# GpSimd's queue in a mixture-of-experts block: the place of the scatters in the program, and weight requests paced six pieces back instead of three

### Which function is being tuned?

```python
def ffn(x):                                   # x: (tokens, 1024)
    gates = softmax(x @ Wg.T)                 # 16 experts
    scores, inds = top_k(gates, 2)
    scores = scores / sum(scores)
    h = silu(x @ We_gate[e].T) * (x @ We_up[e].T)        # hidden 512, for each chosen e
    y = sum over the two chosen e of scores * (h @ We_down[e].T)
    shared = silu(x @ Ws_gate.T) * (x @ Ws_up.T) @ Ws_down.T   # hidden 2048
    return y + sigmoid(x @ Wsg.T) * shared

x = x + 0.5 * ffn(layernorm(x))
x = x + linear_attention(layernorm(x))        # 16 heads
x = x + 0.5 * ffn(layernorm(x))
```

### What does the change do?

Two edits on GpSimd's queue. The scatter of tile k is taken from the end of the loop body of the unit after it, and is put at the head of the body of the next unit but one. And paced() waits, before piece m = 3k + c of the sequence of weight pieces, for the landing of piece m - 6 instead of m - 3.

```diff
             def paced(f, k, c):
-                m = 3 * k + c - 3
+                m = 3 * k + c - 6
                 if m >= 0:
                     e.wait_ge(s_w[(m // 3) % NSTR][m % 3], sw(f, m // 3))
...
             def ffn(f):
                 for n, (kind, a, b) in enumerate(UNITS):
                     i = f * N_G + G0[n]
+                    if n > 1 and UNITS[n - 2][0] == "R":
+                        scatter(f, UNITS[n - 2][1])
                     next_shared(f, n, 0)
                     next_shared(f, n, 1)
                     next_shared(f, n - 1, 2)
...
                         if k + NSTR < NR:
                             paced(f, k + NSTR, 2)
                             weights(f, k + NSTR, 2)
-                        scatter(f, k)
```

### Where does the old version spend its time?

How to read it: one execution, slowest core, us unless ns; L and a number is a source line. 1 busy time by engine, 2 the same in 40 slices (tenths; PEclk the granted TensorE clock), 3 DMA queues, 4 the chain that set the end, 5 groups by cost and what they waited for, 6 DMA issues and landing times.

```text
span 2008.2 us, 27116 instructions; the slowest of 8 cores (1914.7 to 2008.2 us)
## 1 busy us (share of the span) xinstructions
PE 1636.5 (81%) x8770; PEld 762.7 (38%) x8770; DVE 838.8 (42%) x1397; ACT 575.1 (29%) x796; POOL 520.7 (26%) x565
## 2 busy tenths in 40 slices
PE   2698978779796888689999869899986988777891
PEld 1344434334342443234444434344442433333340
DVE  2477323323322322765336545842423322223258
ACT  3511222223131222145545533022221222222210
POOL 1002344243444342000000000144334343434210
PEclk9799999989898998889999989999998999889896
DMA  9645777937346557841430014387795643736878
GB/s 249 129 65 105 150 161 160 181 106 149 72 87 138 116 113 164 214 171 36 84 64 11 27 37 95 74 170 158 162 194 123 138 103 77 145 74 118 161 220 332
DMA packets 89412, 257.79 MB, mean 128 GB/s; under 512 B 40120, under 2 KB 40120, under 8 KB 74944
## 3 DMA queue, kind: packets, MB, share of 16 engines
q0 software_dynamic: 70704, 197.33, 49.3%
q1 hardware_dynamic: 16272, 50.34, 7.0%
q10 hardware_dynamic: 2304, 8.39, 1.3%
HBM read 738.28 MB, written 67.11 MB: 401 GB/s over the span
## 4 chain that ended last, share of the span: by engine, by line
PE 55%; DMA 16%; DVE 8%; issue 7%; another core or an unknown queue 6%; ACT 4%; POOL 2%; ACTq 1%; DVEq 0%; POOLq 0%; SPq 0%
DMA wst<-We,wli 14%; PE pb L371 8%; PE pb L418 7%; PE pb L429 7%; PE pb L386 6%; PE pb L442 6%; PE pb L451 5%; PE pb L558 3%; PE pb L522 3%; PE pb L492 3%; DVE x_sb L1005 3%; PE pb L503 2%; ACT xgT L669 2%; PE pb L343 1%
## 5 line engine op out<-in xcount | busy, mean ns | idle before, releaser
L1005 DVE SCALAR_TENSOR_TENSOR x_sb<-pb,wts,x_sb 128x512 f32<-128x512 f32 x512 | 355.1, 745 | 249.0 <-PE pb L371 206.1
L1193 POOL DMA_INDIRECT wst<-We,wli x282 | 280.4, 994 | 646.7 <-DMA wst<-We,wli 358.4
L631 ACT ACTIVATE sg<-pb 128x512 bf16<-128x512 f32 x224 | 133.7, 597 | 621.1 <-PE pb L418 319.6
L442 PE MATMUL pb<-wst,xgT 128*128 128x512 bf16 x768 | 198.8, 405 | 116.8 <-ACT xgT L669 80.6
L371 PE MATMUL pb<-slab,hTs 128*128 128x512 bf16 x1024 | 258.5, 387 | 20.8 <-DVE x_sb L1005 12.6
L386 PE MATMUL pb<-wst,hT_r 128*128 128x512 bf16 x768 | 198.2, 405 | 79.4 <-DVE hT_r L1023 46.6
L418 PE MATMUL pb<-xnT,slab 128*128 128x512 bf16 x1024 | 249.5, 388 | 7.7 <-ACT xnT L610 3.9
L429 PE MATMUL pb<-xnT,slab 128*128 128x512 bf16 x1024 | 244.4, 382 | 2.2 <-DMA slab<-Ws 2.2
L1030 DVE TENSOR_TENSOR hTs<-sg,pb 128x512 bf16<-128x512 bf16 x128 | 87.8, 686 | 295.5 <-PE pb L429 267.3
L451 PE MATMUL pb<-wst,xgT 128*128 128x512 bf16 x768 | 186.7, 387 | 3.1 <-DMA wst<-We,wli 3.1
L641 ACT ACTIVATE y<-pb 128x512 f32<-128x512 f32 x192 | 114.3, 597 | 256.9 <-PE pb L386 233.6
(11 more groups left out here) (145 smaller groups left out, 1306.9 us busy)
## 6 DMA issues: line engine op xcount, KB each, us to landing
yp<-ypair SPq DMA_DIRECT2D x64, 512.0 KB, 7.4
slab<-Ws POOLq DMA_DIRECT2D x48, 512.0 KB, 11.1
x_sb<-x_in ACTq DMA_DIRECT2D x16, 512.0 KB, 20.2
xnd<-xn SPq DMA_DIRECT2D x32, 256.0 KB, 5.7
out<-x_sb SPq DMA_DIRECT2D x16, 512.0 KB, 6.7
wst<-We POOLq DMA_DIRECT2D x6, 1024.0 KB
wst<-We,wli POOLq DMA_INDIRECT x282
wk<-Wa POOLq DMA_DIRECT2D x1, 2048.0 KB, 15.9
```

The costliest lines, as they stand in the source:

```text
L442: m = e.matmul(pb[0][:, :], xgT[:, a % 2, kc, :], wst[a % NSTR][:, 0, kc * 512:(kc + 1) * 512], start=(kc == 0), stop=(kc == NC - 1))
L631: e.activation(sg[:, i % 2, :], pb[0][:, :], AF.Silu).then_inc(a_sg, 1)
L1005: e.scalar_tensor_tensor(xs, pb[2 + q % 4][:, :], wts[:, 2, t:t + 1], xs, op0=ALU.mult, op1=ALU.add).then_inc(d_ad, 1)
L1193: e.indirect_dma_start(out=wst[s][:, c, :], out_offset=None, in_=We[c][:, :], in_offset=bass.IndirectOffsetOnAxis(ap=wli[:, j:j + 1], axis=0),
```

### How fast was the old version?

| | |
|---|---|
| time, median of 3 | 1994.0 us (1993.15 to 2016.09) |
| profiled execution | 2010.0 us, span of its slowest core (core 1) 2008.2 us |
| spans of the 8 cores | 1914.7 to 2008.2 us; median of cores 0 to 3 1979.4, of cores 4 to 7 1928.9 |
| PE / DVE / ACT / POOL busy | 81% / 42% / 29% / 26% |
| mean granted TensorE clock, core 1 | 0.937 |
| chain that ended last | PE 55%, DMA 16% (of it the expert weights 14%), DVE 8%, issue 7%, another core or an unknown queue 6%, ACT 4%, POOL 2% |

### What happened to the run time?

Run time went down by 3.4%.

The kernel after took 1927.0 us (median of 4, 1916.5 to 1945.3). Beside runs of the kernel before it is faster by 3.4%: ratio 0.966, 95% interval 0.960 to 0.972. The forecast was 1978 us, range 1945 to 2004: the direction was right, the size (16 us, 0.8%) was a quarter of what came (67 us from 1994.0, 3.4%).

What follows compares the result with a forecast made beforehand. TensorE was taken to bound the kernel, except among expert tiles, where it comes to stand for weights. A third of its 57.6 us of weight waits, 19 us, was booked as 16: 1994 - 16 = 1978 us, range 1945 to 2004.

Steps and rivals of the forecast that it cites:

- The scatter half of the change does nothing: On GpSimd's queue: moving the scatter to the next body's head leaves the same instructions in the same order; no gain.
- GpSimd's waits for landings mostly go: GpSimd's 358.4 us of waits for pieces, up to 10 us each, mostly go or become waits for buffer-freeing matmuls.
- What is at stake is TensorE's waits for weights, 57.6 us: Among the expert tiles: TensorE waits for weights 29.4 + 28.2 = 57.6 us, the most directly at stake.
- While a request waits for the third piece back, two are queued behind it, so the engines stay full if those are real: Weight queue: two pieces stay behind the awaited one; if real, DMA engines stay full and earlier requests gain nothing.
- The stall near 515 us: DMA share 0.68 at 107 GB/s, GpSimd blocked 9.31 us: skipped pieces behind, queue dry, an earlier request would fill it.
- Where the DMA share is near 1 during a stall, nothing can be gained; so one stall in three, 19 us: Stalls around 395 and 620 us are bandwidth, no gain; one in three is recoverable, 57.6 / 3 = 19 us.
- The step from 19 us to the forecast's 16: TensorE loses less clock with fewer stalls, but bandwidth-bound next bursts lose some gain again; 16 us booked.
- Slower, if requests in flight on eight cores collide in memory: Bursts collide, pieces land later: half as much again on 57.6 us gives 2023 us; slower by over 2% chance 0.07.

### Why was the prediction right in direction and a quarter of the size?

The forecast was 16 us less, the measured gain 67 us. The main cause of the measured 3.4% (ratio 0.966, 0.960 to 0.972): at distance 3 (each weight request waits for the landing of the piece numbered 3 lower) the pacing often let the weight queue run empty, because the distance is counted in piece numbers and GpSimd issues the pieces in another order. Of 135 paced weight requests of a pass, 17 waited for the request issued directly before them and 34 had just one behind the awaited one. At distance 6 each has at least three. With distance 3 counted in the order of issue, and nothing else changed, the kernel was 2.6% faster than before. With all tiles loading their weights, where the expert weights are 54% of core 1's chain, that same edit took 2656 us to 2541, and distance 6 took it to 2531; the queue was dry for 125 us in the mean of the eight cores, then for 40, then never. In the kernel as it is the dry time went from 325 us to 280 by order of issue and to 261 at distance 6. The part of the gain beyond the 2.6% came with the greater distance; how is not shown.

- *The scatter half of the change does nothing.* Right. The end of one unit's body is followed directly by the head of the next; GpSimd's instructions are the same in the same order.
- *GpSimd's waits for landings mostly go.* Right: 358 us on core 1 became 106; 366 to 100 us in the mean of the eight cores. (The longest of them was 15.0 us, not 10.)
- *What is at stake is TensorE's waits for weights, 57.6 us.* Right as the first term, too small as a bound. The mean over eight cores fell by 40 us (68 to 28), the mean span by 68. Beside those waits TensorE's other waits fell by 16 us (10 of them for ScalarE) and its busy time by 12 us (1621 to 1609), as more matmuls ran at the high clock: 225 of core 1 took over 450 ns in the parts with paced requests before, 82 after. One core's waits were also taken for the whole: in the same trace of before they range from 39 to 111 us over the cores.
- *While a request waits for the third piece back, two are queued behind it, so the engines stay full if those are real.* Wrong, and this is the step that failed. It took the piece number for the order of issue. In the trace of before GpSimd issued one weight request at 485.95 us and the next at 502.85, after 14.58 us of waiting for the former to land. With every request real the queue was dry for 58 and 64 us in the two passes on core 1, and the wait distance was still worth 4.7%. The stall near 515 us, where the DMA share was 0.68, was laid to skipped pieces; there too the request at 521.39 us, the down weights of tile 25, waited 9.31 us for the one issued directly before it.
- *Where the DMA share is near 1 during a stall, nothing can be gained; so one stall in three, 19 us.* Mis-sized, through the step before: waits for weights fell by 59% (40 us of 68), not by a third (19 us of 57.6). A full queue during a stall does not show that the data could not have come earlier. In the trace of before, core 1 stood at 395 to 405 us with a share of 0.97, and from 328 to 338 us its share had been 0.47. That a piece of this very stall could have been moved into that time is argued, not shown. The step from 19 us to the forecast's 16 (some clock regained, some lost again to bandwidth) had no size worked out for either part.
- *Slower, if requests in flight on eight cores collide in memory.* Did not happen: with all tiles loading, the queue of core 1 moved 171 and 177 GB/s at distance 3 and 176 and 177 GB/s at distance 6.

Core 1 before, at the earlier of the two times named (busy PE, PEld, DVE, ACT, POOL; PEclk, DMA share, GB/s):

```profile
328.00:338.00 10.00, 7.05 (x41) 3.22 (x39) 4.53 (x7) 1.02 (x1) 6.14 (x7) 1.00 0.47 144
```

What stays open: with wait distances 4, 5 and 6 the cores of the slower die gained 33, 25 and 17 us in turn, those of the faster die 61, 20 and none. Why the gain falls off more slowly on the slower die was not found.

### What carries over to other kernels?

A look-back such as "wait for piece m - 3" promises a queue depth only if m counts the issues: write out the order in which the engine issues, and count for each wait what stands between the awaited request and the waiting one. In a trace the fault shows as an issuing engine that waits for the landing of the request that it issued last, with a dip of the DMA share around the end of that wait (here from 0.92 to 0.34). And a DMA share near 1 during a stall doesn't acquit the issuing order: look at the share before the stall too.

### What did the runs show of the hardware?

The depth of this queue hardly changed its rate while data moved (core 1 with all tiles loading: 171 and 177 GB/s at distance 3, 176 and 177 at distance 6, 178 twice at distance 3 in the order of issue); what changed was the time in which nothing moved.

On cores of the slower die, engines that waited for TensorE also started late: in the trace of before, core 1, the transposes of L355 start at 641.93 us and last 0.39 us, and VectorE's copy that waits for them starts at 653.92. Matmul ends are modelled, so the trace can't tell whether the transposes or the signal of their end came late. The DMA is no reason for it: its share from 640 to 650 us was 0.05. Timeline of core 1 before:

```profile
641.93 0.39 PE L355 MATMUL pb<-ident,h_r 128*128 128x128 bf16 x4
...
653.92 0.42 DVE L1023 COPY hT_r<-pb 128x512 bf16<-128x512 bf16 x1 [14.48 <-remote]
```

The view of waits puts such idle time down to "remote", that is to no instruction it knows: 158 to 270 us a core, added up over all engines, on cores 0 to 3 before (the slower die), 152 to 261 us on cores 4 to 7 after (again the slower die), and at most 0.5 us on cores 6 and 7 before and on cores 0 to 3 after. Cores 4 and 5 before, on the faster die, show 82 and 46 us. What causes it was not found.
